# A Macaron block (routed FFN, state-space mixer, routed FFN): shorter routing arithmetic, operations moved between stages, and a last stage in five parts

## What was changed

- `choose` finds the first expert among equal logits by a running sum instead of a product with descending weights and a maximum; `place_slots` reads the counts from PSUM, rounds up to whole tiles by adding and subtracting a large constant, and finds both slots with one product and one reduction.
- `place_owners` of the second run of a pair, `find_shares` and the last work on the projections move from before the tile stage into its steps; ScalarE no longer waits for the owners.
- ScalarE runs a one-element Gelu after the exponentials, ahead of each tile stage.
- The statistics of `("x", 2)` and `("a", 1)` are found in one chain over both (`find_two_norms`); ScalarE's order and TensorE's order around it change, with eight warming matmuls ahead of the mixer of group 1 (and 10 instead of 7 at the kernel's start).
- `find_norm(("c", 0))` moves from ahead of the last two `take_result` to behind them; ScalarE takes over some of the normalisation from VectorE.
- Gathers and the last stage go in parts of 4, 4, 4, 2 and 2 steps.

```diff
-norms = [("x", 0), ("x", 1), ("c", 0), ("a", 0), ("c", 1), ("a", 1), ("x", 2), ("x", 3), ("c", 2)]
-norms += [("c", 3, k) for k in range(QUADS)]
+PARTS = [(0, 4), (4, 8), (8, 12), (12, 14), (14, 16)]
+norms = [("x", 0), ("x", 1), ("c", 0), ("a", 0), ("c", 1), ("x", 2), ("a", 1), ("x", 3), ("c", 2)]
+norms += [("c", 3, part) for part in range(len(PARTS))]
...
-                for quad in range(QUADS):
+                for part, (low, high) in enumerate(PARTS):
                     for k in range(2):
-                        for j in range(4 * quad, 4 * quad + 4):
+                        for j in range(low, high):
                             pool.indirect_dma_start(
...
+            def load_gelu():
+                nc.scalar.activation(gelu_probe[:, :], ones[0:1, 0:1], ACT.Gelu)
...
             exp_gap(0)
             exp_gap(1)
+            load_gelu()
             wait_unit(act, ("logits", 1))
-            act.wait_ge(owner_ready, GROUPS)
             for g in range(GROUPS):
                 tiles(g)
-            apply_norm(("c", 0), 2, 3)
+            apply_norm(("c", 0), 1, 2, 3)
...
             wait_unit(act, ("o", 0, 3))
-            apply_norm(("a", 1), 1, 2)
+            apply_norm(("a", 1), 1)
             copy_turned("aT", 1, 0)
+            apply_norm(("a", 1), 2)
             copy_turned("aT", 1, 1)
+            copy_turned("aT", 1, 2)
             apply_norm(("a", 1), 3)
-            copy_turned("aT", 1, 2)
+            silu_gates(1, 0)
             copy_turned("aT", 1, 3)
-            for k in (0, 1):
-                apply_norm(("x", 2), k)
-                split_high(2, k)
-            for k in (0, 1, 2):
-                silu_gates(1, k)
+            apply_norm(("x", 2), 0)
+            split_high(2, 0)
+            silu_gates(1, 1)
+            copy_conv(1, 1)
+            silu_gates(1, 2)
+            apply_norm(("x", 2), 1)
+            split_high(2, 1)
...
-            apply_norm(("x", 3), 0, 1, 2, 3)
-            split_high(3, 0, 1, 2, 3)
+            for k in range(QUADS):
+                apply_norm(("x", 3), k)
+                split_high(3, k)
             exp_gap(2)
             exp_gap(3)
+            load_gelu()
             wait_unit(act, ("logits", 3))
-            act.wait_ge(owner_ready, RUNS)
             for g in range(GROUPS):
                 tiles(GROUPS + g)
-            apply_norm(("c", 2), 2, 3)
+            apply_norm(("c", 2), 0, 1, 2, 3)
...
             pe.wait_ge(ones_ready, 1)
-            warm_up(7)
+            warm_up(10)
...
             finish_mixer(0)
-            for k in range(QUADS):
+            wait_bank(pe, ("aT", 1, 0))
+            warm_up(8, bank(("aT", 1, 0)))
+            for k in (0, 1, 2):
                 turn_normed("aT", 1, ("a", 1), k)
-            for k in (0, 1, 2):
+            for k in (0, 1):
                 gate_product(1, k)
             ranks(2)
+            turn_normed("aT", 1, ("a", 1), 3)
             conv(1, 1)
-            gate_product(1, 3)
+            for k in (2, 3):
+                gate_product(1, k)
...
+            def find_two_norms(key, other, eps):
+                n = norms.index(key)
+                find_scale(st[:, :], mean[:, :], var[:, :], t2[:, :], rstd[:, n:n + 2], shift[:, n:n + 2], eps).then_inc(stats_ready, 2)
+                dve.wait_ge(stats_ready, n + 2)
...
-                    settle(nc.vector.tensor_tensor(r1[:, :, :], lg[:, :, :],
-                                                   best[k][:, :].unsqueeze(1).to_broadcast(every), ALU.is_equal))
-                    settle(nc.vector.tensor_tensor(r1[:, :, :], r1[:, :, :], first_of, ALU.mult))
-                    settle(nc.vector.tensor_reduce(t1[:, :], r1[:, :, :].rearrange("p e j -> p j e"),
-                                                   X_AXIS, ALU.max))
-                    settle(nc.vector.tensor_tensor(pick[k][:, :, :], first_of,
-                                                   t1[:, :].unsqueeze(1).to_broadcast(every), ALU.is_equal))
+                    settle(nc.vector.tensor_tensor(equal, e_last, best[k][:, :].unsqueeze(2).to_broadcast(
+                        [P, STEPS, EXPERTS]), ALU.is_equal))
+                    settle(nc.vector.tensor_tensor_scan(seen.rearrange(flat_steps), not_expert0[:, :, :].rearrange(flat_steps),
+                                                        equal.rearrange(flat_steps), 0.0, ALU.mult, ALU.add))
+                    settle(nc.vector.scalar_tensor_tensor(pick[k].rearrange("p e j -> p j e"), seen, 1.0, equal,
+                                                          ALU.is_equal, ALU.mult))
...
-                settle(nc.vector.tensor_copy(counts[:, :, :], bank(key)[:, 0:2 * EXPERTS]))
-                free_now(dve, key)
-                settle(nc.vector.tensor_scalar(whole_i[:, :], counts[:, 1, :], float(TILE - 1), None, ALU.add))
-                shift_bits = TILE.bit_length() - 1
-                settle(nc.vector.tensor_scalar(whole_i[:, :], whole_i[:, :], shift_bits, None,
-                                               ALU.arith_shift_right))
-                settle(nc.vector.tensor_scalar(whole[:, :], whole_i[:, :], float(TILE), None, ALU.mult))
+                counted = bank(key)[:, 0:EXPERTS]
+                everywhere = bank(key)[:, EXPERTS:2 * EXPERTS]
+                settle(nc.vector.tensor_scalar(whole[:, :], everywhere, TILE / 2 - 0.5, ROUND_TO_TILE, ALU.add, ALU.add))
+                settle(nc.vector.tensor_scalar(whole[:, :], whole[:, :], ROUND_TO_TILE, None, ALU.subtract))
                 settle(nc.vector.tensor_tensor_scan(ends[:, :], ones[:, 0:EXPERTS], whole[:, :], 0.0,
                                                     ALU.mult, ALU.add))
                 settle(nc.vector.tensor_tensor(start_f[:, :], ends[:, :], whole[:, :], ALU.subtract))
-                settle(nc.vector.tensor_tensor(start_f[:, :], start_f[:, :], counts[:, 0, :], ALU.add))
-                settle(nc.vector.tensor_tensor(rank[:, :, :], rank[:, :, :], r1[:, :, :], ALU.subtract))
+                settle(nc.vector.scalar_tensor_tensor(start_f[:, :], start_f[:, :], -1.0, counted, ALU.add, ALU.add))
+                free_now(dve, key)
...
-                for k in range(2):
-                    settle(nc.vector.tensor_tensor(r1[:, :, :], rank[:, :, :], pick[k][:, :, :], ALU.mult))
-                    settle(nc.vector.tensor_reduce(slot_f[:, k, :], r1[:, :, :].rearrange("p e j -> p j e"),
-                                                   X_AXIS, ALU.add))
+                settle(nc.vector.tensor_tensor(picks[:, :, :, :], picks[:, :, :, :],
+                                               rank[:, :, :].unsqueeze(1).to_broadcast([P, 2, EXPERTS, STEPS]), ALU.mult))
+                settle(nc.vector.tensor_reduce(slot_f[:, :, :], picks[:, :, :, :].rearrange("p k e j -> p k j e"),
+                                               X_AXIS, ALU.add))
...
             def step(r, i, tile, e, before):
                 split_hidden(tile)
                 if before is not None:
                     take_result(*before)
+                if r % GROUPS == 0 and i == 0:
+                    place_owners(r + 1)
+                if r == 0 and 17 <= i < 20:
+                    finish_projections(i - 17)
+                if r == 0 and i >= 20 and i < 22 or r == 2 and 12 <= i < 14:
+                    find_shares(r + i % 2)
...
             def tiles(first):
-                rest = run_pair(dve, first, step, start_run)
-                if first == 0:
-                    find_norm(("c", 0), LN_EPS_FFN)
-                for tile, e in rest:
+                for tile, e in run_pair(dve, first, step, start_run):
                     take_result(tile, e)
-                if first != 0:
-                    find_norm(("c", 2), LN_EPS_FFN)
+                find_norm(("c", 2 * (first // GROUPS)), LN_EPS_FFN)
...
             add_mixed(0, 3)
-            find_norm(("a", 1), LN_EPS_BLOCK)
+            measure(("x", 2), 3)
+            split_ones(2)
+            find_two_norms(("x", 2), ("a", 1), LN_EPS_BLOCK)
             apply_norm(("a", 1), 0)
-            measure(("x", 2), 3)
-            find_norm(("x", 2), LN_EPS_BLOCK)
-            split_ones(2)
             choose(2)
-            split_low(2, 0, 1)
             place_slots(2)
-            split_low(2, 2, 3)
+            split_low(2, 0)
             place_owners(2)
             add_out_bias(1)
+            split_low(2, 1, 2, 3)
...
             place_slots(3)
             split_low(3, 2, 3)
-            place_owners(3)
-            find_shares(2)
-            find_shares(3)
             tiles(GROUPS)
-            apply_norm(("c", 2), 0, 1)
...
-            for k in range(QUADS):
-                collect(3, [k])
-                measure(("c", 3), k)
-                find_norm(("c", 3, k), LN_EPS_FFN)
-                apply_norm(("c", 3, k), k)
-                scale_rows(("c", 3, k), k)
-                add_rows(1, k)
-                dve.sem_inc(x_final, 1)
```

(34 more changed lines are left out.)

134 lines of the change are left out of this document (67 added, 67 removed).

## The computation

```python
def _ffn(x):                       # x: rows of tokens
    logits = x @ Wr.T + br
    topk_vals, topk_idx = jax.lax.top_k(logits, 2)
    topk_w = softmax(topk_vals)
    for e in range(8):
        cw = sum(topk_w * (topk_idx == e))
        out += cw * (gelu(x @ W1[e].T + b1[e]) @ W2[e].T + b2[e])
    return layernorm(out + x) * ln_w + ln_b

def _mixer(x):
    x_conv = silu(depthwise_conv3(x @ w1.T + b_w1))
    x_ssm = ssm(x_conv)            # 16 states for each channel, a scan along the sequence
    return x_ssm * silu(x @ v1.T + b_v1) @ w2.T + b_w2

x = x + 0.5 * _ffn(layernorm(x))
x = x + _mixer(layernorm(x))
x = x + 0.5 * _ffn(layernorm(x))
```

## Where the time went without the edit

| | |
|---|---|
| median of 3 executions | 533.16 us (528.64 to 534.27) |
| the profiled execution, its own time | 533.57 us |
| span of the profiled execution | 531.9 us |
| TensorE / VectorE / ScalarE / GpSimd busy | 386.2 (73%) / 416.0 (78%) / 312.8 (59%) / 281.5 (53%) us |
| mean granted clock of TensorE | 0.869 |
| chain of waits, share by engine | TensorE 45%, VectorE 19%, GpSimd 16%, issue 9%, DMA 6%, ScalarE 4% |
| GpSimd's indirect DMAs: 128 scatters, 128 gathers | 141.7 us, 131.8 us |

### Profiler output for the unedited kernel

How to read it: one execution, slowest core, us unless ns; L and a number is a source line. 1 busy time by engine, 2 the same in 40 slices (tenths; PEclk the granted TensorE clock), 3 DMA queues, 4 the chain that set the end, 5 groups by cost and what they waited for, 6 DMA issues and landing times.

```text
span 531.9 us, 13160 instructions
## 1 busy us (share of the span) xinstructions
PE 386.2 (73%) x4213; PEld 356.4 (67%) x4213; DVE 416.0 (78%) x1130; ACT 312.8 (59%) x393; POOL 281.5 (53%) x297
## 2 busy tenths in 40 slices
PE   8891059999999991598748997489999999940000
PEld 8460048999989991598648987479999899930000
DVE  4698978887878999946998658868666679886786
ACT  3645829888878882441519614598888788830000
POOL 5077778872077712777000577577700577318770
PEclk9995569999999998699956999599999999995555
DMA  8945735655386641112000011347553767523221
GB/s 293 379 111 169 268 99 106 134 146 122 82 147 157 152 86 44 51 46 56 0 2 1 27 56 49 65 105 151 151 112 91 136 148 159 107 56 123 70 75 45
DMA packets 96595, 58.19 MB, mean 109 GB/s; under 512 B 63250, under 2 KB 87570, under 8 KB 96018
## 3 DMA queue, kind: packets, MB, share of 16 engines
q1 hardware_dynamic: 88340, 40.55, 29.9%
q0 software_dynamic: 8192, 16.79, 12.4%
HBM read 16.38 MB, written 28.87 MB: 85 GB/s over the span
## 4 chain that ended last, share of the span: by engine, by line
PE 45%; DVE 19%; POOL 16%; issue 9%; DMA 6%; ACT 4%; SPq 0%; DVEq 0%; ACTq 0%; POOLq 0%
POOL stage L544 10%; PE z_ps L865 7%; PE z_ps L866 7%; PE y_ps L882 7%; PE z_ps L867 7%; PE y_ps L884 7%; PE y_ps L886 7%; POOL slot_x L528 6%; DVE st L1092 2%; DMA stage<-slot_y,slots 2%; ACT xn L618 1%; PE z_ps L808 1%; DVE xn L1378 1%; DMA slot_y<-tile_y 1%; DVE halves L1152 1%
## 5 line engine op out<-in xcount | busy, mean ns | idle before, releaser
L544 POOL DMA_INDIRECT stage<-slot_y,slots x128 | 131.8, 1030 | 129.3 <-issue 76.6
L528 POOL DMA_INDIRECT slot_x<-halves,slots x128 | 141.7, 1107 | 106.6 <-DVE halves L1152 67.8
L659 ACT ACTIVATE hid<-z_ps,scales 128x1024 f32<-128x1024 f32 x92 | 102.4, 1114 | 26.6 <-PE z_ps L867 26.3
L1305 DVE SCALAR_TENSOR_TENSOR split_buf<-hid,scales,split_buf 128x1024 f16<-128x1024 f32 x46 | 59.3, 1289 | 26.2 <-ACT split_buf L663 25.8
L1305 DVE SCALAR_TENSOR_TENSOR turned<-hid,scales,turned 128x1024 f16<-128x1024 f32 x46 | 59.2, 1287 | 25.9 <-ACT turned L663 25.5
L882 PE MATMUL y_ps<-W2T,turned 128*128 x368 | 64.1, 219 | 2.4 <-DVE tile_y L1314 1.6
L882 PE MATMUL y_ps<-W2T,split_buf 128*128 x368 | 64.1, 219 | 2.3 <-DVE tile_y L1314 1.6
L884 PE MATMUL y_ps<-W2T,split_buf 128*128 x368 | 64.0, 219 | 0.0
L884 PE MATMUL y_ps<-W2T,turned 128*128 x368 | 64.0, 219 | 0.0
L886 PE MATMUL y_ps<-W2T,split_buf 128*128 x368 | 64.0, 219 | 0.0
L886 PE MATMUL y_ps<-W2T,turned 128*128 x368 | 64.0, 219 | 0.0
(11 more groups left out here) (268 smaller groups left out, 984.2 us busy)
## 6 DMA issues: line engine op xcount, KB each, us to landing
slot_y<-tile_y SPq DMA_DIRECT2D x92, 128.0 KB
slot_x<-tile_y SPq DMA_DIRECT2D x2, 2816.0 KB, 10.1
resid<-in_x SPq DMA_DIRECT2D x8, 256.0 KB, 9.8
stage<-in_W1T SPq DMA_DIRECT2D x1, 2048.0 KB, 14.6
stage<-in_W2T SPq DMA_DIRECT2D x1, 2048.0 KB, 18.1
slot_x<-halves,slots POOLq DMA_INDIRECT x128, 2.3
stage<-slot_y,slots POOLq DMA_INDIRECT x128, 2.5
vec<-in_vectors SPq DMA_DIRECT2D x1, 1024.0 KB, 11.1
```

The source lines that it names most:

```text
L528: pool.indirect_dma_start(out=slot_x[g], in_=halves[:, g, j, :], in_offset=None, out_offset=bass.IndirectOffsetOnAxis(ap=slots[:, g, k, j: ...
L544: pool.indirect_dma_start(out=stage[:, g, k, j, :], out_offset=None, in_=slot_y[g], in_offset=bass.IndirectOffsetOnAxis(ap=slots[:, g, k, ...
L659: nc.scalar.activation(hid[:, half], z_ps[half][:, :, :], ACT.Gelu, scale=INV1).then_inc(gelu_done, 1)
L1305: nc.vector.scalar_tensor_tensor(hid_lo[tile.slot], hid[:, half], SH, hid_hi[tile.slot], ALU.mult, ALU.subtract).then_inc(h_ready, 1)
```

## Timing with the edit

Faster: a run takes 0.77% less time than it did.

| | before | after |
|---|---|---|
| median us (19 runs each) | 533.74 (528.64 to 536.14) | 528.42 (525.8 to 530.35) |
| ratio, with 95% interval | | 0.9923 [0.9904, 0.9942] |
| profiled execution: time, span us | 533.57, 531.9 | 527.71, 526.0 |
| mean granted clock of TensorE | 0.869 | 0.849 |

The changed kernel is faster by 0.8%: by the ratio 4.1 us, by the medians 5.3. The forecast was 8.2.

The account below looks back on a forecast made before the run. The kernel was taken as a chain of stages with different limits, TensorE pacing the tile stages, and the change acting on the seams: +0.7 - 2.9 - 4.2 - 1.8 = -8.2, so 525.0 us, range 520.5 to 530.0.

Parts of the forecast that it names:

- a gain of over 1%: Whole kernel: faster by over 1% was given 0.72, within 1% 0.22, slower by over 1% 0.06.
- The work moved into the tile steps: Tile stages: TensorE sets the pace and VectorE has slack, so owners, shares and projections mostly hide; charged 0.7 us.
- Start: Before the first Gelu: table load of 1.28 us off the chain, first scatter about 1.6 us earlier; together -2.9.
- The late statistics of group 0: Mixer of group 0: starts about 2.8 us later, but its scans waited about that long behind a gather; counted 0.
- Ahead of run 2: Before the second tile stage: slots nearly 6 us, scatter about 4 us earlier; 2.9 us counted plus 1.28 table load, -4.2.
- the other condition: Before the second tile stage: TensorE also waits for run 3's ranks, which come with group 1's mixer; not all gain arrives.
- The second table load: Before the second tile stage: taking this load off was counted as 1.28 us of the -4.2.
- Tail: Last part: with two steps operations on rows halve, statistics chain stays; about -2.3, less some backlog, -1.8 us.
- some backlog from the part before: Last stage: deduction for the preceding part's unfinished work, taking the tail's gain from about -2.3 to -1.8 us.
- The strongest way to the other side: Tile steps receiving moved work: VectorE paces them, its 9.4 us and 3.4 us of late statistics land against 8.9; 537 us.

Follow-up runs that it names:

- run 3: Not a follow-up kernel: a stage inside every kernel here, the second run of the second pair, worked in the second tile stage; no time or ratio of its own.

## Afterwards

### Why the prediction was right in its direction and wrong in its size

The forecast was 525.0 us, 8.2 less than before; 4.1 came by the ratio. The direction was right and the time was inside the range; a gain of over 1%, held the likeliest, didn't come.

**The main cause of the outcome.** Two terms of the sum carry the shortfall. The work taken off ahead of run 2, forecast at 4.2 us less, gave 1.3 in the profiled pair and 2.9 in a second pair of traces: the scatter there started only 0.5 and 1.7 us sooner, not 4, and TensorE was then released by another condition, the ranks of run 3 (the counts that give run 3's picks their slots). The last stage, forecast at 1.8 us less, came out 0.3 and 0.8 us longer, because its fifth part makes VectorE its limit: with four parts alone, the kernel takes 1.8 us less. A third piece that the change moved, the owners of the next run, stands on the chain of waits in the first tile step; put back ahead of the stage alone, the kernel takes 2.1 us less. With four parts and the owners ahead together, the ratio to the kernel before is 0.9863, against 0.9910 for the whole change under the same conditions, which is about 2.5 us. (These kernels, those named below and the second pair load their tiles by plain copies, which by itself moved neither the kernel before, 0.9988 [0.9956, 1.002], nor its distance to the changed one, 4.0 us.)

Step by step:

- *The work moved into the tile steps should mostly hide, 0.7 us.* Mis-sized, by the reason given. In the middle of a stage TensorE sets the pace (from 113 to 209 us of the kernel before it is busy 87.2 of 96 us) and VectorE has some slack (81.6). In the first step TensorE waits for the low halves, and VectorE has 0.9 us to spare. The owners take 2.3 us there and push the second low half from 2.18 to 3.53 us behind the first one, and the first result from 5.57 to 6.46. The lag of 0.8 to 0.9 us stays to the end of the stage, once in each of the two stages. That the two tile stages and the first mixer together still came out 0.7 us longer in both pairs of traces, as forecast, is luck: a gain from the late statistics covered part of the owners' loss of about 1.7.

- *Start: 1.6 us of shorter routing and 1.28 of table load taken off, 2.9.* The pieces are nearly as counted: from VectorE's first operation on the logits to the slots it takes 8.97 us, before 10.33, and the load runs at 59.96, in ScalarE's idle time. But from the first scatter DMA to the first Gelu it takes 49.7 us with the load off the chain, and 49.9 before: GpSimd issued run 0's scatter with one more slow DMA, and the last one landed in 3.14 us instead of 2.29, which together is as much as the load was. The routing alone, put into the kernel before, gained nothing that could be measured (531.33 us against 531.06). The profiled pair shows 5.6 us at this point because the logits of run 0 took 6.83 us before and 3.64 after and began 1.3 us sooner; the second pair shows 1.5. That the profiled pair gives more than was forecast is luck: in another trace of the kernel before the logits took 5.01 us. The longer warming ahead of them, 20 products and not 14, wasn't counted at all; with 14 the changed kernel takes 1.2 us more by the medians, which isn't clear of noise, and its trace has the same 3.64 us.

- *The late statistics of group 0: 0.* Nearly right. It was argued that the mixer starts later and had waited anyway. Missed was that before, the last two results of the stage waited for these statistics, and the results' stores release the gathers. With the statistics put back ahead alone, the gathers come 2.6 us later and the mixer gives 1.9 back, so that some 0.7 us stay in the trace; the time is 1.8 us longer by the ratios, with intervals that overlap.

- *Ahead of run 2: one statistics chain and the routing less, so the slots nearly 6 us and the scatter 4 us earlier, 2.9 of it arriving, and 1.28 for the table: 4.2 together.* The step that failed is that removed VectorE operations make the slots earlier by their sum. The joint chain ends 5.3 us after the last add, where the first of the two chains had ended after 3.7, for it takes the second set of statistics before it can begin. The count of the picks came 3.1 us sooner, and the ranks then waited 4.35 us for TensorE, which was on other products. That left 1.7 us at the slots, and behind the high halves 0.5 at the scatter, not 4; in the second pair it is 3.1 and 1.7. The two differ by TensorE's pace: the sixteen gate products ahead of the ranks took 3.2 us in the profiled execution and 1.8 in the other. The prediction had named the other condition, the ranks of run 3 behind the mixer of group 1, and had counted it as a deduction of about a microsecond; in all eight traces of kernels with this change it is what releases TensorE. The second mixer's first add comes 46.5 us after the first mixer's last, against 44.8 before (45.2 to 46.7 and 44.8 to 45.1 over all traces), so even what was earlier is partly lost there. TensorE was released 0.6 us sooner behind that add in the profiled pair, 1.4 in the second. The second table load is off the chain as forecast, but of its 1.28 us only 0.7 arrived in the profiled pair, since the first tile's products ran at half the pace.

- *Tail: 1.8 us less.* Wrong in its sign. It was right that two steps halve the operations on rows, and that the statistics chain stays (3.0 us for four steps and for two); what it does to the stage was written off as "some backlog from the part before". A part of two steps takes VectorE 6.5 us, and the gathers bring two steps in 5.0, so the next to last part is late and the last one starts 6.95 us after the last gather's issue instead of waiting for it. With four parts VectorE waits 1.90 us for the last gather, the end comes 54.4 and 54.7 us after the first gather in two traces instead of 56.2 to 56.5, and the kernel takes 1.8 us less.

- *The strongest way to the other side: VectorE paces the tile steps, 537 us.* It happened in one step of each stage and in the last stage, at the price of one or two microseconds, not twelve.

What stays open: why undoing both costs gives 2.5 us by the ratios and not 3.9, and how much of the start's gain is that of the longer warming. No run takes back the joint statistics chain and the new order ahead of run 2 alone, so the account of that term rests on the traces.

### What to carry to other kernels

Idle time of an engine says that work can be hidden there, not where: in the first step of the stages here VectorE had 0.9 us to spare and lost more to work of 2.3, while the shares, put into middle steps, left no mark (with the owners out again, the second stage takes 128.3 us from first Gelu to first gather, before 128.4 to 128.7). Before a dependent stage is cut into finer parts, hold the fixed time of a part (here 3.0 us of statistics in 6.5) against the pace at which its data comes (5.0). And a term that makes a thing earlier is worth no more than the distance to the next condition of the same wait, so look up who would release the waiting engine then, and count only up to that.

### What the runs showed of the hardware

**Matmuls at half pace under a full clock in the record.** The windows view of the kernel before, ahead of and in the logits of run 0, and in the logits of run 2 (columns: PE, PEld, DVE, ACT and POOL busy with counts, granted clock, DMA share, GB/s):

```profile
8.00:16.00 8.00, 8.00 (x40) 8.00 (x38) 3.94 (x26) 4.73 (x11) 1.40 (x5) 1.00 1.05 369
276.90:280.20 3.30, 3.30 (x17) 3.30 (x16) 2.96 (x17) 1.56 (x4) 0.00 (x0) 0.50 0.02 5
```

A logits product took 0.21 us in both (6.83 us for 32, and 3.42 for 16), although the record has a granted clock of 1.00 (2.4 GHz) in the first stretch and 0.50 (1.2 GHz) in the second. In the kernel after they took 0.11 us (3.64 for 32), under the same 1.00 in the record. So the clock row of the first microseconds of an execution isn't to be read by itself; the duration of equal products tells the pace. The Trainium skill, "TensorE: Matmul & The Clock Gate", in its section "Seeing it yourself", warns that clock events in a trace can mislead; these rows agree (0.21 us at 1.00 and at 0.50).

**The load of a table costs 1.28 us and no more here.** In the kernel before, the load ahead of the first Gelu starts at 76.37 and the Gelu at 77.66. The Trainium skill, "ScalarE: Activation LUTs", section "What ACT_TABLE_LOAD costs", gives 1.28 us for the load and 1.38 more for a drain; the load agrees with this trace (1.28 us), and no such time lies between the load and the Gelu behind it (1.29 us from start to start). In the kernel after, none lies ahead of a load either: the exponentials of 59.62 end at 59.94, and the load starts at 59.96.

**A scatter issued earlier doesn't land earlier by the same amount.** The last scatter DMA of run 0 landed 2.29 us after its issue in the kernel before and 3.14 in the kernel after; over all traces it is 2.23 to 3.43 us. Whether the next scatter follows at once doesn't decide it: with the next DMA issued 1.3 us behind, it landed in 3.14 us in the kernel after, and in 2.23 and 2.24 us in the kernels with the owners or the statistics put back. What makes single issues on GpSimd take 1.4 to 3.07 us instead of 0.96 wasn't tried.
